# Eight-core attention and ternary FFN block: first two head parts group by group, W_proj ternarised before W_fc, W_fc used from the ternary ring, last four layer norms in a pipeline

### What does this kernel compute?

```python
# x: (8, 2048, 2048) f32, one (2048, 2048) entry for each core
def attn(x):                                   # on layernorm(x)
    q, kv = x @ W_q.T, x @ W_kv.T              # 16 heads of 128
    qf, kvf = fft(q), fft(kv)                  # over the 128 of a head
    qf, kvf = qf / norm(qf), kvf / norm(kvf)
    kvf = cumsum(kvf, axis=sequence)
    return real(ifft(qf * kvf)) @ W_o.T
def ffn(x):                                    # on layernorm(x)
    h = square(relu(x @ ternary(W_fc).T))      # W_fc (8192, 2048)
    return rms_norm(h) @ ternary(W_proj).T     # W_proj (2048, 8192)
# ternary(w): in groups of 64, s = mean|w|; s * clip(round(w / s), -1, 1)
x = x + layernorm(attn(layernorm(x)))
x = x + layernorm(ffn(layernorm(x)))
```

### What was edited?

- Attention: the first eight steps take K and Q of the first head pair group by group (steps 0 and 1 are group 0, and so on), so the x tiles of a group are turned before every second step. Three fold buffers instead of two, both first parts are folded up front (16 fold steps), four x buffers instead of three, and the layer norm's statistics of a later tile are issued before the copies.
- The six first loads of ternary tiles are issued once all 16 normalised tiles are made. Ternary slots: one for every step from step 8 on (56), then 16 with the output tiles, then 56 with the W_fc steps of group 0; none with W_proj chunks.
- The 64 tiles of W_proj are made ternary first. 60 of the 64 W_fc tiles are used in group 0 straight from the ternary ring one step after they are made (and also stored for groups 1 to 3); four come through w1s. A buffer is loaded again once its store has landed and TensorE has used it.
- The transposing loads of group 1's x3T go from W_fc chunks of group 0 to W_proj chunks of group 0, two for each of eight chunks; those of group 2 follow.
- The last four layer norms: x2 goes into four buffers that are loaded during group 1; each step runs over all four tiles, and the result is made and stored in halves.

```diff
@@ helpers
-    return o % 3 if o < 8 else o % 5
+    return o % 3 if o < 16 else o % 5
+def a_part(n):
+    return (n % 2, n // 2) if n < 8 else (n // 4, n % 4)
+def a_turn(n):
+    return (n // 2 * 4, n // 2 * 4 + 4) if n < 8 and n % 2 == 0 else (0, 0)
 def a_slot(n):
-    return (n - 4) // 5 * 4 + (n - 4) % 5 if n >= 4 and (n - 4) % 5 != 4 else None
-def fc_slot(g, m):
-    return 64 + m // 4 * 3 + m % 4 if g == 0 and m % 4 != 3 else None
-def pj_slot(g, c):
-    return 112 + c if g == 0 and c < 19 else None
+    return n - 8 if n >= 8 else None
+NA = NSTEP - 8
+I0 = NA + NTT
+NPRE = I0 - 68
+LASTI = 131
+def fc_order(g):
+    if g:
+        return [(None, m, False) for m in range(NM)]
+    order, pre = [], 0
+    for i in range(I0, LASTI + 1):
+        order.append((i, i - 68, True))
+        if pre < NPRE and (i - I0) * NPRE >= pre * (NM - NPRE):
+            order.append((None, pre, False))
+            pre += 1
+    return order
+def fc_use(t):
+    for s, (i, m, direct) in enumerate(fc_order(0)):
+        if direct and m == t - 64:
+            return s + 1
+    return None
@@ tensor_program
-            for f in range(8):
+            for f in range(16):
                 fold_step(f)
...
-                for m in range(NM):
-                    u, n = 80 * g + m, 64 * g + m // 2
-                    w = chunk_wait(n)
+                for s, (slot, m, direct) in enumerate(fc_order(g)):
+                    u = 80 * g + s
+                    tern_pair(slot)
+                    if direct:
+                        pe.wait_ge(s_tpr, 64 + m + 1)
+                        w = tw[(64 + m) % WRING]
+                    else:
+                        w = chunk_wait(g, m // 2)[:, m % 2 * 2048:(m % 2 + 1) * 2048]
                     b = ffn_bank(u)
...
-                                if tt == 0:
-                                    pe.wait_ge(s_h2, 64 * g + k + 1)
+                                if tt == 0 and (g or k == 0):
+                                    pe.wait_ge(s_h2, 64 * g + k + 1 if g else 64)
...
-                        tern_pair(pj_slot(g, 8 * d + kc))
@@ vector_program
             for n in range(NSTEP):
-                if n < 4:
-                    for i in range(4 * n, 4 * n + 4):
-                        x1_copy(i)
-                        if i + 2 < NTT:
-                            ln1_stats(i + 2)
+                for i in range(*a_turn(n)):
+                    if i + 2 < NTT:
+                        ln1_stats(i + 2)
+                    x1_copy(i)
+                    if i + 2 < NTT:
+                        ln1_nmr(i + 2)
...
             for tt in range(4):
-                ln4(12 + tt)
+                ln4_shift(12 + tt)
+            for tt in range(4):
+                ve.wait_ge(s_r4, 13 + tt)
+                ve.scalar_tensor_tensor(nm4[tt], mv4[tt][:, 0:1], -1.0, r4[tt], op0=ALU.mult,
+                                        op1=ALU.mult).then_inc(s_nm4, 1)
+            for tt in range(4):
+                ve.wait_ge(s_x2p, 13 + tt)
...
+                for c in range(2):
+                    cs = slice(c * 1024, (c + 1) * 1024)
+                    ve.scalar_tensor_tensor(x2e[tt][:, cs], gb[tt][:, cs], r4[tt], x2e[tt][:, cs], op0=ALU.mult,
+                                            op1=ALU.add).then_inc(s_out, 1)
@@ scalar_program
             for tt in range(4):
-                ln4_rstd(12 + tt)
+                ln4_root(12 + tt)
+            for tt in range(4):
+                se.wait_ge(s_nm4, 13 + tt)
+                se.wait_ge(s_x2e[tt], NDMA)
+                se.activation(x2e[tt], x2e[tt], AF.Identity, bias=nm4[tt]).then_inc(s_x2p, 1)
@@ gpsimd_program
             def tern_load(t):
                 if t >= WRING:
                     tstored(gp, t - WRING)
-                gp.dma_start(out=tw[t % WRING], in_=(w1t[t] if t < 64 else w2t[t - 64])
+                    if fc_use(t - WRING):
+                        gp.wait_ge(s_f, fc_use(t - WRING))
+                gp.dma_start(out=tw[t % WRING], in_=(w2t[t] if t < 64 else w1t[t - 64])
                              ).then_inc(s_tl[t % WRING], NDMA)
...
             raw_load(1)
+            gp.wait_ge(s_x1, 6)
+            raw_load(2)
+            gp.wait_ge(s_x1, 11)
+            raw_load(3)
+            gp.wait_ge(s_x1, 16)
             for t in range(WRING):
                 tern_load(t)
...
+                if g == 1:
+                    for t in range(NTERN - WRING, NTERN):
+                        tstored(gp, t)
+                    gp.wait_ge(s_tpr, NTERN)
+                    for j in range(4):
+                        gp.dma_start(out=x2e[j], in_=x2s[(12 + j) * P:(13 + j) * P, :]).then_inc(s_x2e[j], NDMA)
@@ sync_program
+            chunks = [(g, i) for g in range(NG) for i in range(64) if g or i < NPRE // 2 or i >= 32]
...
-                if g == 0 and 4 <= i < 20:
-                    x3T_load(1, i - 4)
-                if g < 2 and 36 <= i < 52:
-                    x3T_load(g + 2, i - 36)
+                if g == 0 and 36 <= i < 44:
+                    x3T_load(1, 2 * i - 72)
+                    x3T_load(1, 2 * i - 71)
+                if g == 0 and 44 <= i < 60:
+                    x3T_load(2, i - 44)
+                if g == 1 and 36 <= i < 52:
+                    x3T_load(3, i - 36)
```

More of the change, by code:

```diff
@@ L47, in a_prev, with a_folds, a_no, chunk_no @@
     return None
-def a_slot(n):
-    return (n - 4) // 5 * 4 + (n - 4) % 5 if n >= 4 and (n - 4) % 5 != 4 else None
-def fc_slot(g, m):
-    return 64 + m // 4 * 3 + m % 4 if g == 0 and m % 4 != 3 else None
-def pj_slot(g, c):
-    return 112 + c if g == 0 and c < 19 else None
+def a_part(n):
+    return (n % 2, n // 2) if n < 8 else (n // 4, n % 4)
+def a_turn(n):
+    return (n // 2 * 4, n // 2 * 4 + 4) if n < 8 and n % 2 == 0 else (0, 0)
+def a_folds(n):
+    part, g = a_part(n)
+    if n < 4 or part == 15:
+        return None
+    return (8 * 2 + 2 * (n - 4), 8 * 2 + 2 * (n - 4) + 1) if n < 8 else (8 * (part + 1) + 2 * g, 8 * (part + 1) + 2 * g + 1)
+def a_no(n):
+    return n // 2 if n < 8 else n // 8 * 4 + n % 4
+def a_slot(n):
+    return n - 8 if n >= 8 else None
[17 more added lines that the diff above has]
+            return s + 1
+    return None
+def chunk_no(g, i):
+    n0 = NPRE // 2 + 32
+    if g:
+        return n0 + 64 * (g - 1) + i
+    return i if i < 32 else NPRE // 2 + i - 32
 def build_nc():
@@ L98, in build_nc @@
         s_b4, s_mv4, s_l4, s_r4, s_nm4 = (sem("ln4_" + x) for x in ("stats", "mv", "log", "rstd", "nmr"))
-        s_xl = [sem(f"x_loaded{i}") for i in range(3)]
+        s_xl = [sem(f"x_loaded{i}") for i in range(4)]
         s_x1, s_tr, s_trD, s_trA = sem("x1_made"), sem("x1_turned"), sem("x1T_copied_dve"), sem("x1T_copied_act")
@@ L124, in build_nc @@
         s_x2p, s_out = sem("x2_shifted"), sem("out_made")
+        s_x2e, s_oend = [sem(f"x2_end_loaded{i}") for i in range(4)], sem("out_end_stored")
         s_ost = [sem("out_stored0"), sem("out_stored1")]
@@ L172, in build_nc @@
         raw = [bf(64 + 8 * i, 4096) for i in range(2)]
-        fold = [bf(80 + 8 * i, 4096) for i in range(2)]
+        fold = [bf(o, 4096) for o in (80, 88, 194)]
         G = [[bf(96 + 2 * g + c, T) for c in range(2)] for g in range(NG)]
@@ L181, in build_nc @@
         qv = [bf(128 + 2 * i, 2 * T) for i in range(2)]
-        xb1 = [f32(122 + 8 * i, D) for i in range(3)]
-        x1 = [bf(146 + 4 * i, D) for i in range(2)]
+        xb1 = [f32(154 + 8 * i, D) for i in range(4)]
+        x1 = [bf(186 + 4 * i, D) for i in range(2)]
         tw = [bf(154 + 4 * i, 2048) for i in range(WRING)]
@@ L199, in build_nc @@
         x2b = [f32(112, D), f32(146, D)]
+        x2e = [f32(154 + 8 * i, D) for i in range(4)]
         rt = [bf(120, T), bf(121, T), bf(203, T)]
@@ L209, in qr, with chunk_used @@
             return tile.rearrange("p (k q) -> p k q", q=P)
-        def chunk_used(e, n):
-            g, i = n // 64, n % 64
+        def chunk_used(e, g, i):
             d, kc = (i - 32) // 8, (i - 32) % 8
             if i < 32:
-                e.wait_ge(s_f, 80 * g + 2 * i + 2)
+                e.wait_ge(s_f, 80 * g + 1 + [m for _, m, _ in fc_order(g)].index(2 * i + 1))
             elif kc == 7:
@@ L297, in tensor_program @@
             pe.wait_ge(s_const, 2 * NDMA)
-            for f in range(8):
+            for f in range(16):
                 fold_step(f)
             for n in range(NSTEP):
[L301 to L304, removed]
+                for i in range(*a_turn(n)):
+                    x1_turn(i)
                 for c in range(2):
                     att_output(2 * n + c)
-                    if part < 15:
-                        fold_step(8 * (part + 1) + 2 * g + c)
+                    if a_folds(n):
+                        fold_step(a_folds(n)[c])
                 tern_pair(a_slot(n))
@@ L494, in att_step @@
             def att_step(n):
-                (q_step if n // 4 % 2 else k_step)(n)
```

(85 more changed lines are left out.)

67 lines of the change are left out of this document (31 added, 36 removed).

### What did one profiled run look like?

The page is one execution under the profiler, slowest core; times in us unless marked ns, Lnnn a source line. Parts: engine busy times, 40 slices in busy tenths (PEclk is TensorE's granted clock), DMA queues, the critical chain, the costliest instruction groups (busy, mean ns, idle before and its releaser), DMA issues.

```text
span 3153.6 us, 39910 instructions; the slowest of 8 cores (3120.7 to 3153.6 us)
## 1 busy us (share of the span) xinstructions
PE 2781.9 (88%) x14336; PEld 1351.4 (43%) x14336; DVE 1129.2 (36%) x1616; ACT 1081.4 (34%) x1265; POOL 171.1 (5%) x316
## 2 busy tenths in 40 slices
PE   3699999988976666887879999999999999999994
PEld 2345454533432333444434444444444444444442
DVE  4567777764657344554330211000210000210001
ACT  4577677753546444564320221000221000220001
POOL 0001111110000011111000000000000000000000
PEclk9699999999998878898999999999999999999997
DMA  9266667665898999999994564544664444754442
GB/s 213 85 124 140 137 140 150 143 145 153 247 238 238 215 185 204 233 230 200 194 226 145 191 223 147 166 155 146 202 205 149 140 147 147 229 185 147 142 142 103
DMA packets 211869, 548.13 MB, mean 174 GB/s; under 512 B 45664, under 2 KB 62048, under 8 KB 201440
## 3 DMA queue, kind: packets, MB, share of 16 engines
q1 hardware_dynamic: 161376, 335.84, 36.6%
q0 software_dynamic: 48000, 192.96, 28.8%
q10 hardware_dynamic: 2304, 16.78, 1.6%
HBM read 511.97 MB, written 117.44 MB: 200 GB/s over the span
## 4 chain that ended last, share of the span: by engine, by line
PE 68%; DMA 15%; DVE 6%; ACT 5%; issue 4%; SPq 2%; ACTq 0%; DVEq 0%; POOL 0%; POOLq 0%
PE pall L386 25%; PE pall L369 22%; PE pall L290 14%; DMA arena<-w2t 5%; DMA w2s<-arena 4%; PE pall L242 2%; SPq L904 2%; ACT arena L609 2%; PE pall L400 2%; DMA arena<-qvs 1%; DVE small L527 1%; DVE arena L522 1%; ACT arena L715 1%; DMA arena<-w2s 1%; PE pall L342 1%
## 5 line engine op out<-in xcount | busy, mean ns | idle before, releaser
L386 PE MATMUL pall<-arena 128*128 128x512 bf16 x4096 | 913.5, 381 | 29.5 <-DMA arena<-w2s 17.2
L369 PE MATMUL pall<-arena 128*128 128x512 bf16 x4096 | 899.0, 382 | 33.9 <-DMA arena<-w1s 33.9
L369 PEld LDWEIGHTS pall<-arena 128*128 128x128 bf16 x4096 | 403.9, 99 | 520.6 <-issue 48.3
L386 PEld LDWEIGHTS pall<-arena 128*128 128x128 bf16 x4096 | 397.2, 98 | 487.7 <-issue 40.0
L290 PE MATMUL pall<-arena 128*128 128x512 bf16 x2048 | 491.6, 384 | 20.8 <-ACT arena L648 12.2
L577 DVE TENSOR_TENSOR arena<-arena 128x512 bf16<-128x512 bf16 x256 | 108.6, 425 | 717.6 <-ACT arena L743 717.0
L609 ACT ACTIVATE arena<-arena 128x2048 bf16<-128x2048 bf16 x128 | 245.1, 1914 | 303.9 <-DMA arena<-w2t 287.0
L743 ACT ACTIVATE arena<-pall 128x512 bf16<-128x512 f32 x256 | 150.6, 592 | 522.9 <-PE pall L369 522.9
L590 DVE BATCH_NORM_STATS2 small<-pall 128x6 f32<-128x512 f32 x64 | 44.6, 699 | 766.0 <-PE pall L386 765.9
L760 ACT CAST arena<-pall 128x512 bf16<-128x512 f32 x64 | 36.8, 586 | 792.1 <-DVE small L590 792.1
L290 PEld LDWEIGHTS pall<-arena 128*128 128x128 bf16 x2048 | 197.8, 99 | 243.1 <-issue 35.3
(11 more groups left out here) (56 smaller groups left out, 1398.1 us busy)
## 6 DMA issues: line engine op xcount, KB each, us to landing
arena<-w1s SPq DMA_DIRECT2D x128, 1024.0 KB, 5.8
arena<-w2s SPq DMA_DIRECT2D x128, 1024.0 KB, 6.0
arena<-w1t POOLq DMA_DIRECT2D x64, 512.0 KB, 8.0
w1s<-arena POOLq DMA_DIRECT2D x64, 512.0 KB, 4.4
arena<-w2t POOLq DMA_DIRECT2D x64, 512.0 KB, 12.2
w2s<-arena POOLq DMA_DIRECT2D x64, 512.0 KB, 12.1
arena<-xn ACTq DMA_DIRECT2D x16, 1024.0 KB, 9.7
arena<-xn SPq DMA_DIRECT2D x16, 1024.0 KB, 9.1
```

The source lines that it names most:

```text
L369: h = pe.matmul(b, w[:, o:o + P], x3[:, k * T:(k + 1) * T], start=(k == 0), stop=(k == NK - 1))
L386: h = pe.matmul(b, h2[:, o:o + P], w[:, :, k8, :], start=(k == 0), stop=(k == NM - 1))
```

### How long did it take before?

| what | value |
|---|---|
| time, 3 runs | 3138.99 us median (3138.62 to 3145.0) |
| profiled execution, its own time | 3155.18 us, span 3153.6 us (slowest core) |
| spans of the cores | 3120.7 to 3153.6 us, granted clock 0.949 to 0.954 |
| TensorE busy | 2781.9 us (88%) |
| VectorE, ScalarE busy | 1129.2 us, 1081.4 us (36%, 34%) |
| W_fc matmuls (L369) of group 0 | from 1032.1 us to about 1433 us |
| W_proj matmuls (L386) of group 0 | from about 1435 us; the W_fc matmuls of group 1 begin at about 1740 us |
| W_fc matmuls of group 1 | from about 1740 us to 1961.0 us |
| last matmul | ends at about 3109.3 us |
| TensorE's waits, 1000 to 1660 us | 120.9 us for L609 (ternary abs), 33.9 us for w1s, 17.2 us for w2s, 12.3 us for L760 |
| TensorE's waits, 0 to 300 us | 23.2 us for L456, 18.7 + 8.6 us for L643, 22.6 us for wkv, 6.5 + 4.7 us for L648 |
| 470 to 630 us (attention) | TensorE busy 156.24 of 160 us, VectorE 124.18, ScalarE 115.61, DMA share 0.70 |
| 1100 to 1260 us (W_fc, group 0) | TensorE busy 101.73 of 160 us, clock about 0.8, DMA share 1.06 and 1.22 |

### What did the forecast say?

The prediction took TensorE to bound the kernel outside group 0 of the FFN, where loads share the DMA engines, and the kernel's two ends. Terms -60 - 40 - 22 + 7 - 3 = -118 gave 3021 us, range 2970 to 3080.

### Faster or slower?

The edit saved 2.4% of the run time.

The changed kernel takes 3065.28 us (median of 4 runs, 3064.16 to 3067.78), against 3141.99 us for the kernel before in all its runs: a ratio of 0.9756, with a 95% interval of 0.9738 to 0.9773, or about 77 us less. 3021 us was forecast. Ratios are to the kernel before, timed beside each kernel.

What follows compares the result with a forecast made beforehand.

Steps and rivals of the forecast that it cites:

- W_proj of the first group: W_proj stage of FFN group 0: it loses all its ternary tiles and falls from about 304 to near 245 us, minus 60.
- W_fc of the first group: W_fc stage of FFN group 0: fewer loads but 56 to 60 ternary tiles instead of 48, 401 to 362 us, minus 40.
- the step that a ring buffer goes through a store and a load in about three slots: W_fc of group 0: 12.2 + 12.1 us give about 8 us a slot; attention's 8.0 + 4.4 would give 4.2.
- The 5.8 us of the forecast: Slot time assumed for W_fc of group 0, in between the bounds: 60 x 5.8 + 4 x 3.5 = 362 us.
- The end: After the last copy: pipelined, four 2.0 us shifts and one 2.35 us product, last store about 3122 us, half as large, minus 22.
- Attention: Attention stage: eight more ternary tiles add 8 x 0.86 = 7 us to TensorE; its start was put at minus 3.
- The start: Start of attention: eight more folds in front, about 1.4 us each, roughly offset by fewer DMA collisions and better-filled turns, minus 3.
- The way to the other side: W_fc of group 0: store and load still take 24 us, stage 512 us, 111 more, kernel about 3170 us; slower given 0.09.

### Why was the prediction right in its direction and half too large?

The forecast was a gain of 118 us, the measured one is 77. The main cause of the gain is that the ternary work is done before W_proj of the first group begins. With no ternary tile left in it, that stage fell from 303.6 to 235.3 us, which is what it takes in every later group; with the 27.7 us of the W_fc stage and the gap before it, the two carry 96 us of gain, and the end of the kernel 16. Attention and the W_o folds gave 32 back. That leaves 81 us by the stages' medians, 77 by the times. Of the gain that was forecast and did not come, attention is the largest part, 24 us; W_fc with its gap is 12, the end 6, and the W_o folds, at which nothing was forecast and which were not looked into, 4.

- **W_proj of the first group, forecast -60 us, measured -68.3.** Right, and for the reason given, by the traces: before, TensorE waited 44.6 of 305 us there and made nine pair sums at a granted clock of 0.93; now it is busy in all of 235 us, at 1.00. No run put ternary tiles back into this stage.
- **W_fc of the first group, forecast -40 us, measured -12.5, or -27.7 with the gap ahead of it.** Direction right, and so is that the removed loads matter: with 30 loads of 1 MB put back, as many as the change had removed, and nothing waiting for them, the stage rose from 380.8 to 427.8 us. With that traffic the change would have made stage and gap longer than before (447 against 428 us); 60 tiles go with the stage now and not 48. The term was mis-sized for two reasons. The base was the stage of the profiled core, 401 us, when the median of the eight cores was 393.3: in that execution the slowest core was some 9 us longer in this stage than the median, 5 in the output tiles, 4 in attention and not at all in groups 1 to 3. And the step that a ring buffer goes through a store and a load in about three slots named the wrong chain. Store and load are down to 4.2 and 8.3 us, as in attention, which by that step gives 4.2 us for a slot; it takes 5.95. The chain that holds the stage is load, abs and sign, relu, square, three products and the issue of the next load, 17.8 us for three tiles. Eight buffers instead of six, with loads issued two tiles further ahead, brought the stage from 380.8 to 331.9 us with the same work, which shows that the ring is what holds it at six; DMA bandwidth is not, since its share rose from 0.80 to 0.96 and the stage still got shorter. At eight the store's landing, 9.3 us by then, holds it. The 5.8 us of the forecast came close by luck: they were taken between two bounds, of which neither describes this loop.
- **The end, forecast -22 us, measured -15.9.** The forecast counted four shifts of 2.0 us on ScalarE and one product of 2.35 us behind them. The products are the slower of the two: eight halves took 9.66 us in a row on VectorE, after the four small root steps, so the last store was issued 16.7 us after the last matmul and not 12.7. And a store half as large hardly landed sooner: the span ends 11.5 us after it, and 12.0 us after the last one before. All 4.2 MB of stores are issued within 8.4 us here and leave at 210 GB/s in the mean, so I put it down to the stores still under way ahead of the last; no run tested that.
- **Attention, forecast +7 us for eight more tiles and -3 for its start, measured +28.0.** This is the step that failed. After step 7, 56 steps took 18.9 us more for 12 more tiles (the forecast counted eight, but before, four of its 48 went with steps 4 to 7). By the program that is 27 pair sums where 22 were, 1.9 us each by the timeline, so some 10 us of TensorE. About 5 us more it stands idle waiting for ScalarE's fold copies (17.6 us from 150 us on, against 12.2 before), which now have a tile's abs or sign in the queue with them in every step and not in four of five; between 320 and 640 us it was busy 307.2 us, against 310.7. Some 4 us are not assigned. This division rests on the program and the traces; no run changed the number of tiles.
- **The start, forecast -3 us, measured +9.1 to the end of step 7.** The forecast had the eight further folds at 1.4 us each, 11 us, and set them off against fewer DMA collisions and better-filled turns. The set-off isn't there. With the old start put back, attention fell from 699.8 to 684.3 us and the kernel from 3065 to between 3047 and 3055 us; with the old start but all folds in front it was 693.2 us. To the end of step 7 the folds in front cost 9.6 us and the new grouping about 5. With only the statistics put back behind the copies nothing changed (699.3 us). So two of the three parts that were tried are losses and the third is indifferent; the four x buffers and the late ternary loads were kept in all of them and weren't tried alone. With them and the old order step 7 ended 5 us earlier than before, 1.9 us of it one pair sum fewer.
- **The way to the other side,** a slot of 8.3 us because store and load go on taking 24 us, did not come: the DMA share fell from 1.05 to 0.80 between 1100 and 1350 us and the two landings to 12.5 us together.

The two waits in attention, from 150 us on, the first of after and the second of before:

```profile
PE pall L343 <- ACT arena L717: 17.6, 14, 1.3
```

```profile
PE pall L290 <- ACT arena L648: 12.2, 10, 1.3
```

Not settled: how much of the 68.3 us would have come from making W_proj ternary first without using W_fc from the ring. It wasn't tried.

### What carries over to other kernels?

For a ring of buffers write down the whole loop from one load's issue to the next one that it allows, with the in-order work of every engine in it, and divide by the tiles between the two; a landing time alone gives neither the right bound nor the right cure, and here two more buffers were worth 49 us where the loads that had been removed were worth 47. Then write it down again for the new number of buffers: with eight it went through the landing of a store, which with six it did not. Work that is put "in front" where an engine seems idle still costs most of its length if it stands ahead of what everything waits for (here 9.6 of 11 us). Take stage lengths from the median of the cores before subtracting: here the slowest core was 9 us longer than the median in the very stage that was to be shortened. And have some runs that leave a stage alone: this one moved by 6 us between them.

### What was not expected of the hardware?

- 30 loads of 1 MB that nothing reads, beside the ternary tiles, brought the DMA share from 0.80 to 0.97, the landing of a casting load of 512 KB from 8.3 to 10.4 us and of a store from 4.2 to 6.8 us. In the kernel before, at 1.05, they were 12.2 and 12.1 us: the store reacts more than the load. The share does not fix it either: with eight buffers, at 0.96, they were 8.8 and 9.3 us.
- Sixteen transposing loads moved between stages left no change that can be told from its spread (380.1 and 380.8 us, where the same stage spans 374.7 to 381.0).
- A share of DMA time of 0.80 was not near the limit: with two more buffers the stage ran at 0.96 and 202 GB/s instead of 173, and 49 us shorter. Loads landed only 0.5 us later; stores took more than twice as long, 9.3 us instead of 4.2.
